# Seven last tiles of a mixture-of-experts stage with y buffers, pad rows and semaphores of their own

## The chip, the cores and the metric

The kernel runs on one core of a Trainium2 chip. What counts is the time of one execution in device microseconds (us), as the median of several runs. Five engines work side by side, each with its own queue of instructions: PE (TensorE, matrix products), DVE (VectorE), ACT (ScalarE), POOL (GpSimd) and SP (which only issues transfers here). They meet through semaphores alone. Transfers (DMAs) are issued by SP, ACT and POOL.

## The reference, cut to what matters

One layer of a model on 2 x 512 rows of 512 numbers: a cross-attention-like part, a local attention, and then a mixture of eight experts, each part added to its input. Only the last part is touched:

```
scores, chosen = softmax over the 2 largest of 8 gate values, per row
h   = relu(x @ W1[e] + b1[e])          # 512 -> 1024
y   = h @ W2[e] + b2[e]                # 1024 -> 512
out = x + sum over a row's two experts of score * y
```

There are 1024 rows and each picks two experts, so 2048 (row, expert) pairs are computed.

## The kernel before

The pairs are sorted by expert and packed into **slot tiles** of 128 rows. An expert's last tile may be part full, so up to 16 + 7 = 23 tiles can be needed (`SLOT_TILES`); at least 16 always are (`FULL_TILES`). How many are filled is known only on the chip, from the routing. With these inputs 19 are filled (tiles 0 to 18) and 4 are empty (tiles 19 to 22). Slots without a pair are **pads**: they point at 128 spare rows behind the 1024 real ones, both in `x3_rows` (the normed input in DRAM, read by the tiles) and in `sum_rows` (the result in DRAM, which begins as the layer's input).

Before the tiles comes the **routing**: DVE works through a chain of small operations (L1082 to L1180) that needs a few constants from POOL (L519 to L525, counted in `route_consts`) and ends in the tables `slot_token` (which row each slot holds), `tile_used` and others (L1155 to L1164) and, last, in the scores (L1166 to L1180). PE helps with small products, the last of them `cast_scores` (L1532), which stands ahead of its first work on tile 0 in its queue.

Then each tile t goes round the engines. POOL gathers its rows with an indirect DMA (`gather`, L527): it copies the tile's column of `slot_token` into `gather_at`, waits for that copy and issues. PE transposes the rows (`turn_x`), ACT and DVE split them into two parts, PE makes the first products (`up`), DVE adds b1, PE transposes (`turn_hidden`), ACT and DVE apply relu and split, PE makes the second products (`down`), DVE adds b2 into `y_sb` (`take_y`, L1204), ACT multiplies by the score (`give_y`, L763), and POOL adds the 128 rows into `sum_rows` with an indirect DMA that accumulates (`add_rows`, L543). Two adds may hit the same real row, so each add waits until the one of the tile before has landed (L550). The rounds are staggered: in round t of each engine's queue the products `up(t)`, the gathered rows of t+1 and `down(t-1)` stand together.

For an empty tile PE, ACT and DVE skip the products: they still wait for every semaphore of the tile, raise the next one by hand (`when_used` L540, `pass_tile` L786 and L1229) and still run `take_y`, `give_y` and the add, which then goes to pad rows.

SP loads weights and bias rows through all 23 tiles (L453 to L466) and then copies the first half of `sum_rows` to the output (L470); ACT copies the second half after its last tile (L830). Both wait until all 23 adds have landed (L468, L469, L828, L829). Earlier, while the attention part ends, SP stores the eight row blocks of the layer's input to `sum_rows` (L400), those of the normed input to `x3_rows` (L402), and one block of pads to each (L405, L406), among loads of the first expert's weights (L379).

Program order on POOL around the end: add of tile 18, gather of tile 22, then the adds of tiles 19, 20, 21 and 22 (L573 to L578).

## Time and profile before

| | us |
|---|---|
| median of 3 runs | 579.07 (577.1 to 579.89) |
| the profiled execution, its own time | 575.85 |
| its span in the trace | 574.1 |
| PE busy | 464.8 (81% of the span) |
| DVE busy | 342.2 (60%) |
| ACT busy | 210.0 (37%) |
| POOL busy | 154.2 (27%) |

The page of the profile divides the span into 40 slices; in the line of PE the busy share is near full from the tenth of the span on, falls where the routing runs, is full again for the filled tiles, and is next to nothing in the last three slices. The trace itself can be asked for every instruction with its start and length, for what ended the wait before it, and for the chain of work that ended last. Times below are us from the start of the span.

### The profile page before, as it was taken

What the parts mean: (1) busy time and instruction counts of PE and PEld (TensorE: products, weight loads), DVE (VectorE), ACT (ScalarE), POOL (GpSimd) and SP (SyncE); (2) the same over time, 40 slices, a digit from 0 to 9 for tenths busy, and PEclk for the clock granted to TensorE, in tenths of its full rate; (3) what the DMA queues carried; (4) which work ended last, traced back from release to release, by engine and by line L of the source; (5) the groups of instructions that cost most, each with busy time, mean ns of one, the idle gap of its engine ahead of it and who ended that gap; (6) DMA issues with size and microseconds to landing.
All of it is one profiled execution on the core that took longest, in us unless ns stands there. A gap on an engine that the chain in (4) does not pass through costs nothing.

```text
span 574.1 us, 10644 instructions
## 1 busy us (share of the span) xinstructions
PE 464.8 (81%) x3130; PEld 363.7 (63%) x3131; DVE 342.2 (60%) x512; ACT 210.0 (37%) x252; POOL 154.2 (27%) x177
## 2 busy tenths in 40 slices
PE   0786896999998999994289999999999999997100
PEld 0563555878765555873168888888888887785100
DVE  3939767684784777887766776662566637431010
ACT  0766553211115555433055444541444525221110
POOL 1538045000001222000212444353343433322321
PEclk9798988999999999995589999999999999998755
DMA  8950002000000000476267898985479867853645
GB/s 276 393 216 1 1 0 115 33 2 1 1 1 1 2 2 2 174 248 202 74 239 231 230 311 264 303 279 160 106 235 315 278 176 219 260 132 107 156 67 164
DMA packets 34500, 85.77 MB, mean 149 GB/s; under 512 B 4928, under 2 KB 4928, under 8 KB 34432
## 3 DMA queue, kind: packets, MB, share of 16 engines
q1 hardware_dynamic: 26608, 71.11, 35.1%
q0 software_dynamic: 5152, 12.06, 10.7%
q10 hardware_dynamic: 2704, 2.12, 1.4%
q8 instruction: 22, 0.36, 0.2%
q14 instruction: 14, 0.11, 0.1%
HBM read 74.54 MB, written 12.85 MB: 152 GB/s over the span
## 4 chain that ended last, share of the span: by engine, by line
PE 65%; DVE 15%; ACT 8%; DMA 5%; issue 4%; POOL 0%; POOLq 0%; PEldq 0%; SPq 0%; DVEq 0%; ACTq 0%
PE bank L1584 19%; PE head_banks L1610 18%; ACT probsT L724 5%; DVE neg_max L1011 4%; PE head_banks L1411 3%; PE head_banks L1437 3%; PE bank L1397 3%; PE head_banks L1629 3%; PE bank L1386 3%; PE bank L1306 2%; PE bank L1508 2%; DMA x_res<-in_x_dram 2%; DMA x_gath<-x_rows,gather_at 2%; DMA sum_rows<-y_sb,add_at 2%; PE head_banks L1558 2%
## 5 line engine op out<-in xcount | busy, mean ns | idle before, releaser
L1036 DVE TENSOR_TENSOR w_lo<-w_raw,w_hi 128x2048 f32 (+1 forms) x32 | 72.5, 2289 | 15.6 <-ACT w_hi L735 15.6
L1584 PE MATMUL bank<-w_hi,xT_hi 128*128 (+1 forms) x152 | 61.8, 407 | 4.1 <-issue 2.6
L1610 PE MATMUL head_banks<-w_hi,hT_hi 128*128 x152 | 61.7, 406 | 3.8 <-DVE hT_lo L1198 3.8
L767 ACT ACTIVATE y_sb<-y_sb,score_col 128x512 f32<-128x512 f32 x23 | 16.6, 723 | 129.8 <-DVE y_sb L1209 129.8
L735 ACT ACTIVATE w_hi<-w_raw 128x2048 f32 (+1 forms) x32 | 60.5, 1912 | 6.8 <-DMA w_raw<-in_L_ffn_W_dram 3.9
L1610 PE MATMUL head_banks<-w_hi,hT_lo 128*128 x152 | 60.1, 396 | 0.0
L1584 PE MATMUL bank<-w_lo,xT_hi 128*128 (+1 forms) x152 | 60.0, 395 | 0.0
L1610 PE MATMUL head_banks<-w_lo,hT_hi 128*128 x152 | 59.8, 393 | 0.0
L1209 DVE TENSOR_TENSOR y_sb<-head_banks,b_row 128x512 f32<-128x512 f32 x23 | 15.9, 692 | 59.5 <-PE head_banks L1610 40.8
L1011 DVE TENSOR_REDUCE neg_max<-head_banks 128x8 f32<-128x2048 f32 x16 | 36.7, 2292 | 20.1 <-PE head_banks L1411 20.1
L1584 PE MATMUL bank<-w_hi,xT_lo 128*128 (+1 forms) x152 | 47.4, 393 | 0.0
L515 POOL TENSOR_TENSOR oT_lo<-o_f,oT_hi 128x256 fp32r<-128x256 f32 x16 | 11.7, 731 | 124.0 <-DVE oT_hi L1048 124.0
L1198 DVE SCALAR_TENSOR_TENSOR hT_lo<-head_banks,hT_hi 128x512 fp32r<-128x512 f32 x38 | 24.5, 687 | 33.4 <-ACT hT_hi L759 33.4
L552 POOL DMA_INDIRECT sum_rows<-y_sb,add_at x23 | 36.8, 1601 | 24.6 <-POOL add_at L546 17.9
L534 POOL DMA_INDIRECT x_gath<-x_rows,gather_at x23 | 38.5, 1674 | 17.6 <-POOL gather_at L531 17.6
L724 ACT ACTIVATE probsT<-head_banks 128x2048 f32<-128x2048 f32 x16 | 30.0, 1877 | 34.5 <-PE head_banks L1441 34.5
L541 POOL COPY score_col<-slot_score 128x1 f32 (+1 forms) x23 | 4.1, 182 | 130.0 <-ACT y_sb L767 128.8
L1042 DVE RECIPROCAL sum_inv<-bank 128x256 f32<-128x256 f32 x16 | 28.1, 1758 | 18.1 <-PE bank L1456 18.1
L1191 DVE TENSOR_TENSOR h_sb<-bank,b_row 128x512 f32<-128x512 f32 x38 | 24.5, 686 | 20.3 <-PE bank L1584 14.8
L531 POOL COPY gather_at<-slot_token 128x1 int32 (+1 forms) x23 | 28.1, 1222 | 30.8 <-DVE slot_token L1153 23.1
L1584 PEld LDWEIGHTS bank<-w_hi,xT_hi 128*128 128x128 f32 x152 | 29.1, 191 | 10.7 <-issue 3.4
L1610 PEld LDWEIGHTS head_banks<-w_hi,hT_hi 128*128 128x128 f32 x152 | 28.9, 190 | 9.5 <-issue 4.0
(265 smaller groups left out, 977.5 us busy)
## 6 DMA issues: line engine op xcount, KB each, us to landing
w_raw<-in_L_ffn_W_dram SPq DMA_DIRECT2D x34, 1024.0 KB, 5.8
b_row<-in_L_ffn_b_dram SPq DMA_DIRECT2D x23, 512.0 KB, 5.2
b_row<-in_L_ffn_b_dram SPq DMA_DIRECT2D x23, 256.0 KB, 4.3
ctx_sb<-in_ctx_dram SPq DMA_DIRECT2D x2, 2048.0 KB, 19.2
wq_raw<-in_L_attn_w_qkv_dram SPq DMA_DIRECT2D x4, 768.0 KB, 18.3
sum_rows<-x_res SPq DMA_DIRECT2D x9, 256.0 KB, 4.6
x_res<-in_x_dram SPq DMA_DIRECT2D x2, 1024.0 KB, 9.1
x_rows<-x SPq DMA_DIRECT2D x8, 256.0 KB, 3.0
```

Of the source, the lines that this page charges most:

```text
L531: pool.tensor_copy(gather_at[r][:], slot_token[:, bass.ds(t, 1)]).then_inc(picked, 1)
L534: pool.indirect_dma_start(out=x_gath[:, r, :], out_offset=None, in_=x3_dram, in_offset=bass.IndirectOffsetOnAxis(ap=gather_at[r][:].bitcas ...
L552: pool.indirect_dma_start(out=sum_dram, out_offset=bass.IndirectOffsetOnAxis(ap=add_at[r][:].bitcast(U32), axis=0), in_=y_sb[:, r, :], in_ ...
L724: act.activation(probsT[:, n % 2].rearrange("p h a q -> p h (a q)"), head_banks[:], ACT.Exp, scale=HD ** -0.5).then_inc(exp_done, 1)
L735: act.activation(w_hi[:, bass.ds(base + q * QCOLS, QCOLS)], w_raw[:, q % 2, :], ACT.Copy).then_inc(hi_split, 1)
L1011: dve.tensor_reduce(neg_max[:, n % 2], head_banks[:].rearrange("p h (q k) -> p h q k", q=2), AX.X, ALU.max, negate=True).then_inc(max_take ...
L1036: dve.tensor_tensor(w_lo[:, bass.ds(base + q * QCOLS, QCOLS)], w_raw[:, q % 2, :], w_hi[:, bass.ds(base + q * QCOLS, QCOLS)].bitcast(F32), ...
L1042: own.then(dve.reciprocal(sum_inv[:, n % 2, :], banks[n % 2][:, WIN:]))
L1191: last = dve.tensor_tensor(h_sb[:, a * 512:(a + 1) * 512], banks[a], b1_row[:, r, a * 512:(a + 1) * 512], ALU.add)
L1198: last = dve.scalar_tensor_tensor(hT_lo[:, 4 * a:4 * a + 4, :].rearrange("p k t -> p (k t)"), banks[2 + a], 0.0, hT_hi[:, 4 * a:4 * a + 4, ...
L1584: last = pe.matmul(banks[a], x_part[:, k, :], w[:, bass.ds(s + k * H + a * 512, 512)], start=(k == 0 and x_part is xT_hi and w is w_hi), s ...
L1610: last = pe.matmul(banks[4], h_part[:, k, :], w[:, bass.ds(s + DC * H + k * D, D)], start=(k == 0 and h_part is hT_hi and w is w_hi), stop ...
```

## The change

- Tiles 16 to 22 get a buffer each, `y_late` (in place of the two turns of `y_sb`), so `take_y` no longer waits for an earlier add there, and `give_y` takes the score straight from `slot_score`.
- Each of them gets a semaphore of its own, `late_stored[k]`, and 128 pad rows of its own in `sum_rows`. A new table `slot_add` holds where each slot is added; a table `late_count` holds 32 for a filled tile and 16 for an empty one.
- A late add waits for its neighbour's semaphore to reach `late_count` of its own tile: 32 if it is filled, 16 if it is empty. The first 16 of each semaphore come from seven transfers of 32 bytes into a scrap buffer, issued by POOL among the routing constants.
- SP and ACT wait before their copies for the adds of tiles 0 to 15 and then, tile by tile, for `late_count[k]` (`wait_for_filled`), each value being read from SBUF into a register. SP waits for all adds after its copy is issued.
- SP stores eight blocks of pad rows to `sum_rows` where it stored one.
- The loops over tiles 15 to 20 on POOL, ACT, DVE and PE are written out tile by tile; late gathers and adds take their indices straight from the tables, with no copy before.

```
+        for k in range(LATE + 1):
+            sp.dma_start(sum_dram[T + k * P:T + (k + 1) * P, :], x_res[:, 0, :]).then_inc(x2_stored, 16)
...
+        def wait_for_filled(eng):
+            for r in range(2):
+                eng.wait_ge(y_stored[r], 16 * (FULL_TILES // 2))
+            for k in range(LATE):
+                count = eng.value_load(late_count[0:1, bass.ds(k, 1)], min_val=16, max_val=32)
+                eng.nop(nofuse=True)
+                eng.wait_ge(late_stored[k], count)
+                eng.nop(nofuse=True)
...
-            sp.wait_ge(y_stored[0], 16 * ((SLOT_TILES + 1) // 2))
-            sp.wait_ge(y_stored[1], 16 * (SLOT_TILES // 2))
+            wait_for_filled(sp)
             sp.dma_start(out[0], sum_dram[0:L, :]).then_inc(out_stored[0], 16)
+            for k in range(LATE):
+                sp.wait_ge(late_stored[k], 32)
...
+            pool.iota(late_place[:], [[1, TC]], base=-(FULL_TILES - 1), channel_multiplier=0, **exact).then_inc(route_consts, 1)
+            for k in range(LATE):
+                pool.dma_start(late_scrap[0:1, k, :], b_out[0:8].unsqueeze(0)).then_inc(late_stored[k], 16)
             pool.wait_ge(route_consts, 1)
             pool.iota(down8[:], [[-1, E]], base=E, channel_multiplier=0, **exact).then_inc(route_consts, 1)
...
+            def late_add(k):
+                t = FULL_TILES + k
+                if k > 0:
+                    before_it = pool.value_load(late_count[0:1, bass.ds(k, 1)], min_val=16, max_val=32)
+                pool.wait_ge(y_scaled, t + 1)
+                if k > 0:
+                    pool.wait_ge(late_stored[k - 1], before_it)
+                    pool.nop(nofuse=True)
...
+                pool.indirect_dma_start(out=sum_dram, out_offset=bass.IndirectOffsetOnAxis(ap=slot_add[:, t:t + 1].bitcast(U32), axis=0),
+                                        in_=y_late[:, k, :], in_offset=None, compute_op=ALU.add).then_inc(late_stored[k], 16)
...
+            for t in range(FULL_TILES + 3, SLOT_TILES):
+                late_gather(t)
+                late_add(t - 3 - FULL_TILES)
+            for k in range(LATE - 3, LATE):
+                late_add(k)
...
-            dve.wait_ge(route_consts, 6)
+            dve.wait_ge(route_consts, 7)
...
             dve.sem_inc(tables_ready, 1)
+            own.step(dve.tensor_scalar(late_count[:], tile_used[:, FULL_TILES:SLOT_TILES], 16, 16, ALU.mult, ALU.add))
+            own.step(dve.tensor_scalar(late_place[:], late_place[:], 0.0, float(P), ALU.max, ALU.mult))
+            own.join()
+            dve.sem_inc(late_ready, 1)
+            own.then(dve.scalar_tensor_tensor(pad_shift[:], slot_token[:], float(T), late_place[:], ALU.is_ge, ALU.mult))
+            dve.tensor_tensor(slot_add[:], pad_shift[:], slot_token[:], ALU.add).then_inc(adds_placed, 1)
```

The end of POOL's queue, before: the last round of the loop (gather of tile 21, add of tile 18; the loop's branch) and the rounds written out behind it (`slot_token` gives the indices by way of the copies L531 and L546).

```order
L534 DMA x_gath<-x_rows,gather_at_192 128x512 [waits picked]
L541 REGISTER_ALU [waits y_scaled]
L541 COPY score_col<-slot_score 128x1
L546 ISA [waits y_scaled]
L546 COPY add_at_189<-slot_token 128x1
L550 ISA [waits placed]
L552 DMA sum_rows<-y_sb,add_at_189 1152x512 [waits y_stored1]
L568 REGISTER_ALU
L568 COMPARE_AND_BRANCH
L531 COPY gather_at_191<-slot_token 128x1 [waits xg_turned]
L534 DMA x_gath<-x_rows,gather_at_191 128x512 [waits picked]
```

The same place now, from the gather of tile 21 to that of tile 22:

```order
L602 DMA x_gath<-x_rows,slot_token 128x512 [waits xg_turned]
L610 TENSOR_LOAD late_count
L610 ISA x2
L618 DMA sum_rows<-y_late,slot_add 2048x512 [waits y_scaled,late_stored1]
L602 DMA x_gath<-x_rows,slot_token 128x512 [waits xg_turned]
```

Between the add of tile 18 (L618) and the gather of tile 22 the copies and the loop's branch are gone; a read of `late_count` stands ahead of the add's wait.

The end of ACT's queue, before: the branch that closes tile 22, its scaling and the copy to the output.

```order
L767 ACTIVATE y_sb<-y_sb,score_col 128x512 [waits score_picked,y_added]
L810 UNCONDITIONAL_BRANCH [waits h_turned2,hT_hi_ready]
L767 ACTIVATE y_sb<-y_sb,score_col 128x512 [waits score_picked,y_added]
L830 DMA out_dram<-sum_rows 16x16384 [waits y_stored1,y_stored0]
L70 UNCONDITIONAL_BRANCH
```

And now, from the same branch to the second of the seven reads of `late_count` (each a TENSOR_LOAD and two ISA rows, behind the wait for the semaphore of the tile before):

```order
L872 UNCONDITIONAL_BRANCH [waits h_turned2,hT_hi_ready]
L821 ACTIVATE y_late<-y_late,slot_score 128x512 [waits scored,y_added]
L382 TENSOR_LOAD late_count [waits y_stored1,y_stored0]
L382 ISA x2
L382 TENSOR_LOAD late_count [waits late_stored0]
```

Seven such reads stand between the last scaling and the copy (L889 of the changed kernel), which waits for `late_stored6`. SP has the same seven ahead of its copy.

The routing constants on POOL, before:

```order
L520 IOTA token_tile 128x16
L521 IOTA token_row 128x1
L522 IOTA iota_175 128x128
L523 IOTA iota_tc 128x24
L525 IOTA down_177 128x8 [waits route_consts]
```

And now:

```order
L541 IOTA token_tile 128x16
L542 IOTA token_row 128x1
L543 IOTA iota_175 128x128
L544 IOTA iota_tc 128x24
L545 IOTA late_place 128x24
L547 DMA late_scrap<-in_L_attn_b_out_dram 1x8x1 x7
L549 IOTA down_177 128x8 [waits route_consts]
```

The seven small transfers stand ahead of the last constant that DVE waits for.

## Rows read from the trace of the kernel before

**Rows 1.** Chain that ended last, 533 to 575: start, us, what.

```profile
534.24 0.73 ACT y_sb L767
...
538.88 5.52 DMA x_gath<-x_rows,gather_at
...
555.22 4.53 DMA sum_rows<-y_sb,add_at
```

**Rows 2.** Timeline of POOL, 534 to 562: start, us, instruction, [idle before <-releaser].

```profile
536.32 1.61 POOL L552 DMA_INDIRECT sum_rows<-y_sb,add_at  x1 [0.90 <-POOL add_at L546]
...
538.88 1.01 POOL L534 DMA_INDIRECT x_gath<-x_rows,gather_at  x1 [0.75 <-POOL gather_at L531]
...
560.47 1.57 POOL L552 DMA_INDIRECT sum_rows<-y_sb,add_at  x1 [3.48 <-DMA sum_rows<-y_sb,add_at]
```

**Rows 3.** Timeline of DVE, 546 to 556.

```profile
547.17 0.69 DVE L1209 TENSOR_TENSOR y_sb<-head_banks,b_row 128x512 f32<-128x512 f32 x1 [8.47 <-PEq L1548]
551.92 0.69 DVE L1209 TENSOR_TENSOR y_sb<-head_banks,b_row 128x512 f32<-128x512 f32 x1 [4.06 <-PEq L1548]
554.99 0.69 DVE L1209 TENSOR_TENSOR y_sb<-head_banks,b_row 128x512 f32<-128x512 f32 x1 [2.38 <-PEq L1548]
```

**Rows 4.** Timeline of ACT and of its queue, 515 to 576.

```profile
555.72 0.72 ACT L767 ACTIVATE y_sb<-y_sb,score_col 128x512 f32<-128x512 f32 x1 [2.35 <-DVE y_sb L1209]
564.89 0.63 ACTq L830 DMA_DIRECT2D out_dram<-sum_rows  x1
```

**Rows 5.** Transfers by issuing line: engine, count, KB each, median us to landing.

```profile
w_raw<-in_L_ffn_W_dram SPq DMA_DIRECT2D x34, 1024.0 KB, 5.8
...
out_dram<-sum_rows ACTq DMA_DIRECT2D x1, 8.6
```

**Rows 6.** Lines of SP's queue, 505 to 575: ns min/median/max, first and last start.

```profile
L430 SPq TENSOR_LOAD <-tile_loads x5: 264/268/276, 511.8 to 548.4; - x5
...
L432 SPq TENSOR_LOAD <-tile_after x5: 262/268/276, 513.0 to 549.5; - x5
...
L436 SPq COMPARE_BRANCH  x5: 45/45/45, 513.7 to 550.2; - x5
```

**Rows 7.** Timeline of SP's queue, 515 to 576.

```profile
548.05 0.34 SPq L424 DMA_DIRECT2D b_row<-in_L_ffn_b_dram  x1
```

**Rows 8.** Timeline of DVE in the routing, 235 to 335.

```profile
266.69 0.22 DVE L1086 COPY logit<-head_banks 128x64 f32<-128x64 f32 x1 [0.23 <-PE head_banks L1494]
...
280.94 0.17 DVE L1162 TENSOR_SCALAR tile_next<-tile_e 1x24 int32<-1x24 f32 x1
...
281.33 0.17 DVE L1168 CAST score_part<-score 128x16 bf16<-128x16 f32 x1
...
285.30 0.23 DVE L1178 COPY slot_parts<-bank 128x72 f32<-128x72 f32 x1 [1.36 <-PE bank L1536]
```

**Rows 9.** Chain that ended last, 215 to 335.

```profile
281.27 4.05 DMA x_gath<-x_rows,gather_at
```

**Rows 10.** Timeline of POOL, 190 to 340.

```profile
256.94 0.14 POOL L525 IOTA down<- 128x8 f32 x1
...
287.47 0.97 POOL L534 DMA_INDIRECT x_gath<-x_rows,gather_at  x1 [0.75 <-POOL gather_at L531]
...
314.92 2.73 POOL L534 DMA_INDIRECT x_gath<-x_rows,gather_at  x1 [0.77 <-POOL gather_at L531]
...
325.83 2.90 POOL L531 COPY gather_at<-slot_token 128x1 int32 x1
```

**Rows 11.** Timeline of DVE beside the tiles, 235 to 335.

```profile
314.46 4.50 DVE L1036 TENSOR_TENSOR w_lo<-w_raw,w_hi 128x2048 f32 x2 [1.04 <-ACT w_hi L735]
```

**Rows 12.** Timeline of SP's queue and of ACT, 235 to 335.

```profile
235.00 0.45 SPq L406 DMA_DIRECT2D x_rows<-x_res  x1
...
250.75 1.90 ACT L735 ACTIVATE w_hi<-w_raw 128x2048 fp32r<-128x2048 f32 x1
```

**Rows 13.** Busy us by stretch: us, PE, PEld, DVE, ACT, POOL, clock, DMA share, GB/s.

```profile
239.00:242.00 3.00, 3.00 (x21) 2.65 (x20) 2.59 (x8) 0.37 (x3) 0.00 (x0) 1.00 0.18 59
```

## What the change does to the time: the prediction

> **What bounds the kernel now.** I read the slices of the page first: PE is near full up to the 37th slice, and the last three are almost empty. So the filled tiles are a matter of PE, which this change leaves alone, and the tail after them is a matter of who waits for whom. The chain that ended last tells the tail in order of time. The last real result, tile 18, is scaled by ACT from 534.24 on, so it is ready at 534.96 [rows 1]. From there to the end of the span at 574.1 nothing real is computed: 39 us go to one more real add, four empty tiles and the copy out.
>
> What to see in the rows of that tail. POOL issues the add of tile 18 at 536.32, and only behind it, at 538.88, the gather of tile 22 [rows 2]; it lands 5.52 later, at 544.40 [rows 1]. PE's round in which it skips `down` of tile 20 stands behind the transposes of tile 22's rows, so DVE's `take_y` of tile 20 comes at 547.17; those of tiles 21 and 22 follow at 551.92 and 554.99, each let go by PE's queue and not by an add [rows 3]. ACT begins the last scaling at 555.72 [rows 4]. Then the adds: that of tile 21 lands at 555.22 + 4.53 = 559.75, that of tile 22 waits for it and is issued at 560.47 [rows 1, 2], and when it has landed ACT issues its copy at 564.89 [rows 4]. The two copies go out together and ACT's lands after 8.6 [rows 5], at 573.49; 0.6 more to the end of the span. So between the last scaling and the copy lie 564.89 - 555.72 = 9.17 us of waiting for adds of pads, and that is what the change removes. It doesn't remove the rounds of the empty tiles: ACT's copy still stands behind tile 22 in its own queue.
>
> **The change part by part.**
>
> *Gather of tile 22.* A freed add starts 560.47 - 559.75 = 0.72 after its release [rows 1, 2]. With no copies and no loop branch ahead, the add of tile 18 should start near 534.96 + 0.1 + 0.72 = 535.8. It holds POOL for 1.61; the gather then starts at 537.4 if nothing lies between, or at 538.15 if the 0.75 that stands before each gather [rows 2] stays. Against 538.88 that is 0.7 to 1.5 earlier; I take the middle, 1.1. The bound on the bad side is 0. The read of `late_count` ahead of that add is done while POOL waits for tile 18 and costs nothing. As the rounds of tiles 20, 21 and 22 hang on this gather and on PE's queue alone, all of them shift with it, to 555.72 - 1.1 = 554.6 for the last scaling. Those of tiles 21 and 22 were written out without a loop before as well, so their steps (4.75 and 3.07, [rows 3]) hold for the new code.
>
> *The reads before the copy.* On SP two reads from SBUF into registers lie 549.5 - 548.4 = 1.1 apart for two, so 0.55 for one [rows 6]; with two more queue instructions of some 0.08 each a tile costs 0.7 to 0.75, and seven 5.1. I take that for ACT too; 0.85 each would make 6.0. All these semaphores are long raised by then, so this is pure queue time on the path that sets the end. I assume the queue runs on while the last scaling is being executed; if not, it costs its 0.72 more. So ACT's copy starts at 554.6 + 0.1 + 5.1 = 559.8, against 564.89: **-5.1**.
>
> *SP's copy.* SP issued its last load at 548.05 and was through its last branch at 550.2 [rows 6, 7]. It waits for `take_y` of tile 20, so it too shifts by 1.1, and 5.1 of reads later it starts its copy at about 554.3. That is 5.5 before ACT's, so the two copies no longer share the engines for most of their time. A lone transfer of 1 MB stands in the rows as the weight load, 5.8 from issue to landing; the pair took 8.6 [rows 5]. I take 5.8, as the nearest in size, and keep 8.6 as the other end: **-2.8**, or 0. The Trainium skill, page "DMA: Bandwidth & Descriptors", section "Issuing engines are not separate DMA queues", says that transfers from different engines run on the same 16 and interleave, which speaks for the lone copy being faster; its table of bandwidths has 6.15 us for 1 MB, an estimate here, and the sum by it would be 0.35 worse.
>
> *DVE in the routing.* Four small operations stand ahead of the scores. A pair with its join and increment takes 281.33 - 280.94 = 0.39 [rows 8]; two such pairs, the second not joined, make 0.7. PE's last product for the scores ends at 285.28, just before `slot_parts` at 285.30 [rows 8], and the first rows land at 281.27 + 4.05 = 285.32 [rows 9]. PE needs both before tile 0, and they come together, so the 0.7 is not covered: **+0.7**.
>
> *POOL in the routing.* One more constant and seven small transfers go in ahead of the last constant, which ended at 257.08 [rows 10]; DVE needs it at 266.67 [rows 8]. The slack is 9.6. No direct transfer from POOL stands in the trace. The nearest row is an indirect one of 128 rows, 0.97 [rows 10], 1.72 with the 0.75 before it; a transfer of 32 bytes should not cost more than the 0.97, so seven take 6.8 at most and are covered: 0. The other end is 1.72 each: 12.0 + 0.25 against 9.6, +2.7.
>
> *Pad stores.* SP issues seven more of 256 KB, at the 0.45 to 0.5 of the row at 235.00 [rows 12] some 3.5 us, and 1.84 MB move. From 239 to 242 the engines are busy 0.18 at 59 GB/s [rows 13], so full would be some 330 GB/s and the pads 5.6 us of it. The load behind them in SP's queue fills a quarter that ACT reads at 250.75 [rows 12], far behind. I take 0; the other end is +5.6, nothing hidden.
>
> The sum: -5.1 - 2.8 + 0.7 = **-7.2**. The span goes from 574.1 to 566.9, the profiled execution's own time from 575.85 to 568.65. The runs shown have a median 3.2 above that execution; taking the difference over, 579.07 - 7.2 = **571.9**.
>
> **The rivals.**
>
> *The tail is cut by less.* The lone copy takes 8.6 all the same, since what limits it is not the sharing (+2.8), POOL's gather starts no earlier (+1.1), and a read costs 0.85 (+0.9): -7.2 + 4.8 = -2.4, 576.7. For it: no row shows a copy from DRAM to DRAM alone. Against it: both copies together moved 2 MB in the 8.6 in which one would move 1.
>
> *POOL's transfers hold up the routing; this one ends slower.* Beside DVE's split of weights, which runs from 314.46 for 4.50 [rows 11], POOL's gather took 2.73 in place of 0.97, and a copy later 2.90 [rows 10]. The last split of the first expert's weights (L1080) stands in the stretch in which the seven transfers are made. If each took 2.90, POOL would be through at 257.2 + 20.3 + 0.1 = 277.6, 10.9 after DVE needs the constant: -7.2 + 10.9 = +3.7, 582.8. The change is slower than before once each takes more than (9.4 + 7.2) / 7 = 2.4. At 1.72 it would be -4.5. Against it: one split is half of those 4.50, 2.25 of the 9.6. The Trainium skill, page "SBUF — State Buffer", section "Who interferes with whom", says that a two-input operation of DVE keeps GpSimd from reading SBUF, not (as inferred there) from writing descriptors; by that the gather, which reads its indices, was held for its read, and a direct transfer, which reads none, is not held: the sum would stay at -7.2.
>
> *The pad stores are not hidden.* 5.6 more in the stage before the routing: -7.2 + 5.6 = -1.6, 577.5. For it: no row tells how such a burst shares the engines with the stores of x3, which ACT waits for. Against it: the load behind the pads is not read before 250.75 [rows 12], 11 us after the stretch of rows 13 begins.
>
> *More than forecast.* The gather comes 1.5 earlier and the copy lands in less than the load does, as nothing else moves by then (4.3, half the pair's 8.6 [rows 5], an estimate): -7.2 - 0.4 - 1.5 = -9.1, 570.0.
>
> **How the numbers follow.** Half a per cent, 2.9 us, is about what a measurement of this kernel can tell from no change. Forecast 0.66, all of it faster. Less of the tail 0.12 (0.09 within, 0.03 faster). POOL's transfers 0.10 (0.02 faster, 0.04 within, 0.04 slower). Pad stores 0.07 (0.05 within, 0.02 slower if they also delay the stores behind them). More 0.05. Together faster 0.76, same 0.18, slower 0.06. The range runs from 568.5, the case of more with the spread of the runs (some 1.5 to either side), to 577.0, which takes in the case of less; beyond it lie most of POOL's case and half of that of the pads.
>
> **What would show it.** In the profile of the changed kernel: the gather of tile 22 issued 2.5 to 3.2 after ACT's last real scaling ends (3.9 before); seven reads of `late_count` in ACT's and SP's queues, 0.7 to 0.75 apart; SP's copy about 5 us ahead of ACT's, and ACT's landing in about 6; the chain of waits ending through ACT's copy and no longer through an add of pads; `route_consts` not what DVE's first copy in the routing waits for; first products of tile 0 later by 0.7. I am wrong if the copy out still takes 8 us, if DVE waits for POOL ahead of `logit`, or if ACT's products of the x3 stage wait for a transfer for longer than before.

## The result, and the profile after

The changed kernel takes 568.94 us, the median of 4 runs (566.58 to 570.13), against 578.09 for the kernel before in the same comparison (4 runs, 576.14 to 579.89): a ratio of 0.985, with a 95% interval from 0.981 to 0.989. That is 8.8 us less (6.5 to 11.2): 1.5%, clear of noise. The forecast was 571.9, faster, in a range from 568.5 to 577.0. The profiled execution of the changed kernel took 569.26, with a span of 567.2; a second one, from a later comparison, has a span of 567.4.

The stretch that the change was about comes first. ACT's and SP's instructions at the end, in the timeline of the changed kernel (start, us, engine, line, instruction, idle time before it):

```profile
536.10 0.72 ACT L821 ACTIVATE y_late<-y_late,slot_score 128x512 f32<-128x512 f32 x1 [11.00 <-DVE y_late L1273]
...
555.77 0.72 ACT L821 ACTIVATE y_late<-y_late,slot_score 128x512 f32<-128x512 f32 x1 [2.15 <-DVE y_late L1273]
560.93 0.62 ACTq L889 DMA_DIRECT2D out_dram<-sum_rows  x1
```

```profile
555.65 0.62 SPq L489 DMA_DIRECT2D out_dram<-sum_rows  x1
```

The first row is the scaling of tile 18, the second that of tile 22. From the one to the other it took 21.48 us before [rows 1, 4] and 19.67 now; from there to ACT's copy 9.17 before [rows 4] and 5.16 now. SP's copy stands 5.28 ahead of ACT's. What lies in the 5.16, by line in ACT's queue (count, ns min/median/max, first and last start):

```profile
L382 ACTq TENSOR_LOAD <-late_count x7: 272/279/913, 555.8 to 559.7; - x7
```

Seven reads, from 555.8 on, so they run beside the scaling. Then the copies themselves, by issuing line (us from issue to landing):

```profile
out_dram<-sum_rows SPq DMA_DIRECT2D x1, 6.1
out_dram<-sum_rows ACTq DMA_DIRECT2D x1, 5.8
```

Both took 8.6 to 8.7 before, SP's issued 0.12 behind ACT's [rows 4, 5]; SP's line of the kernel before, its issue and its landing:

```profile
565.01 0.62 SPq L470 DMA_DIRECT2D out_dram<-sum_rows  x1
```

```profile
out_dram<-sum_rows SPq DMA_DIRECT2D x1, 8.7
```

And POOL's adds of tiles 18 to 22, with the gather of tile 22 among them:

```profile
537.63 1.58 POOL L618 DMA_INDIRECT sum_rows<-y_late,slot_add  x1 [9.80 <-ACT y_late L821]
539.52 1.00 POOL L602 DMA_INDIRECT x_gath<-x_rows,slot_token  x1 [0.30 <-issue]
541.40 1.58 POOL L618 DMA_INDIRECT sum_rows<-y_late,slot_add  x1 [0.89 <-ACT y_late L821]
549.66 1.57 POOL L618 DMA_INDIRECT sum_rows<-y_late,slot_add  x1 [6.68 <-DMA sum_rows<-y_late,slot_add]
554.39 1.55 POOL L618 DMA_INDIRECT sum_rows<-y_late,slot_add  x1 [3.16 <-DMA sum_rows<-y_late,slot_add]
557.25 1.55 POOL L618 DMA_INDIRECT sum_rows<-y_late,slot_add  x1 [1.32 <-ACT y_late L821]
```

The gather is issued 3.42 after the scaling of tile 18 begins (4.64 before [rows 1, 2]). The adds of empty tiles go out when their own scaling is done: that of tile 21 (554.39) 0.77 after ACT ends at 553.62, and the other three within 0.76 to 0.80, although the profile puts it down to a transfer that had landed before.

Where the time went, stage by stage, for every profiled execution. **x3** runs from DVE's first `x_res` addition (before 230.83, after 230.15) to its copy `logit`; **routing** from there to PE's first transposes of tile 0; **ACT's copy** is its start counted from the scaling of tile 18; **land** is what SP's and ACT's copy took; **tail** runs from that scaling to the end of the span. Us, except the ratio of medians to the kernel before and its 95% interval.

| kernel | x3 | routing | ACT's copy | land SP / ACT | tail | ratio (95%) |
|---|---|---|---|---|---|---|
| before | 35.86 | 18.67 | 30.65 | 8.7 / 8.6 | 39.86 | |
| after | 36.99 | 19.09 | 24.83 | 6.1 / 5.8 | 31.10 | 0.985 (0.981 to 0.989) |
| after_again | 36.74 | 19.10 | 24.25 | 6.3 / 6.0 | 30.71 | 0.985 (0.981 to 0.989) |
| pair | 36.66 | 19.09 | 23.97 | 7.4 / 5.9 | 33.03 | 0.990 (0.987 to 0.993) |
| wait_all | 36.74 | 19.07 | 25.32 | 8.8 / 8.9 | 34.65 | 0.990 (0.987 to 0.993) |
| chained | 36.76 | 19.09 | 24.43 | 5.8 / 7.6 | 35.97 | 0.991 (0.987 to 0.994) |
| reads_early | 36.77 | 19.09 | 20.06 | 6.9 / 8.3 | 31.99 | 0.983 (0.979 to 0.986) |
| gather_ahead | 36.90 | 19.08 | 22.18 | 8.5 / 7.5 | 32.33 | 0.982 (0.977 to 0.987) |
| pads_moved | 35.85 | 19.10 | 24.21 | 6.4 / 5.8 | 30.53 | 0.984 (0.979 to 0.988) |
| tables_moved_again | 37.05 | 18.38 | 25.36 | 6.1 / 6.0 | 31.87 | 0.984 (0.979 to 0.988) |
| skip_adds | 36.70 | 19.09 | 23.87 | 5.7 / 6.0 | 30.26 | 0.979 (0.975 to 0.982) |
| skip_adds_reads_early | 36.88 | 19.09 | 19.88 | 5.8 / 5.9 | 26.29 | 0.975 (0.970 to 0.979) |
| all_four | 35.86 | 18.37 | 18.23 | 6.1 / 7.8 | 26.38 | 0.971 (0.967 to 0.974) |

What is missing to the span is its start (230.2 to 233.0) and the tiles up to number 18 (247.6 to 250.8); the differences there go with no edit (chained has 247.60 and all_four 250.01), so they count as scatter from execution to execution. The changed kernel itself shows this: its two executions have 249.87 and 248.25 there. Behind a pause of PE of some 3 us, the clock granted for its last products is 0.50 of full (the level of 1.2 GHz) from 526 to 532 and 0.85 from 532 to 534 in the one, 0.57 from 528 to 532 and full (2.4 GHz) from 532 to 534 in the other. From before to after the stages make x3 +1.13, routing +0.42 and tail -8.76, together -7.2; with start and tiles the two spans differ by 6.9. The medians differ by 9.15, and the interval of the difference (6.5 to 11.2) holds both. The 2 us in between are in no trace: the traced execution of before is one of that kernel's shortest.

### The profile page after: what moved, and what is told of

It is laid out like the page before. It is cut to its first block, busy times and chain, and to the rows that moved or that the text cites. A ratio compares the mean times of both kernels' runs of the same rounds, so it can differ in the third digit from the quotient of the medians.

```text
span 567.2 us, 10494 instructions
## 1 busy us (share of the span) xinstructions
PE 468.6 (83%) x3130; PEld 366.5 (65%) x3131; DVE 342.4 (60%) x516; ACT 210.2 (37%) x252; POOL 144.8 (26%) x164
## 4 chain that ended last, share of the span: by engine, by line
PE 51%; DVE 19%; ACT 10%; DMA 8%; issue 6%; SPq 2%; PEldq 1%; ACTq 0%; POOLq 0%; DVEq 0%; POOL 0%
PE bank L1650 13%; PE head_banks L1676 13%; ACT probsT L777 5%; DVE neg_max L1070 4%; DMA w_raw<-in_L_ffn_W_dram 4%; DVE w_lo L1095 4%; PE head_banks L1477 3%; PE head_banks L1503 3%; PE bank L1463 3%; ACT w_hi L788 3%; PE bank L1452 3%; PE bank L1372 2%; PE head_banks L1695 2%; DMA x_res<-in_x_dram 2%; DMA x_rows<-x 1%
## 5 line engine op out<-in xcount | busy, mean ns | idle before, releaser
L829 ACT ACTIVATE y_sb<-y_sb,score_col 128x512 f32<-128x512 f32 x16 | 11.6, 724 | 88.1 <-DVE y_sb L1277 88.1
L1676 PEld LDWEIGHTS head_banks<-w_hi,hT_lo 128*128 128x128 f32 x152 | 29.1, 191 | 6.4
L1650 PEld LDWEIGHTS bank<-w_hi,xT_lo 128*128 128x128 f32 x152 | 29.1, 192 | 6.3
L1676 PEld LDWEIGHTS head_banks<-w_lo,hT_hi 128*128 128x128 f32 x152 | 29.3, 193 | 5.7
L1650 PEld LDWEIGHTS bank<-w_lo,xT_hi 128*128 128x128 f32 x152 | 29.2, 192 | 5.5
L558 POOL DMA_INDIRECT x_gath<-x_rows,gather_at x16 | 28.7, 1793 | 12.2 <-POOL gather_at L555 12.2
```

What stands on the lines that cost most here:

```text
L558: pool.indirect_dma_start(out=x_gath[:, r, :], out_offset=None, in_=x3_dram, in_offset=bass.IndirectOffsetOnAxis(ap=gather_at[r][:].bitcas ...
L1650: last = pe.matmul(banks[a], x_part[:, k, :], w[:, bass.ds(s + k * H + a * 512, 512)], start=(k == 0 and x_part is xT_hi and w is w_hi), s ...
L1676: last = pe.matmul(banks[4], h_part[:, k, :], w[:, bass.ds(s + DC * H + k * D, D)], start=(k == 0 and h_part is hT_hi and w is w_hi), stop ...
```

## The experiments

Each is the changed kernel with one edit, unless said otherwise; the times beside it are those of the changed kernel in the table. after_again, pair, wait_all and chained ran side by side, so their medians compare; the others ran beside the kernel before alone, and only their ratios to it compare.

### The changed kernel once more

> The changed kernel as it is, as the base of the others. Theory (the sum of the prediction with the terms of the first trace: ACT's copy 4.0 earlier, its landing 2.8 shorter, pads +1.1, tables +0.6, slower clock in the last products about +1): a span of 566 to 568 us and a ratio to the kernel before of 0.984 to 0.990. Rival (the median's 9 us hold a gain that the trace does not show): a ratio of 0.984 with a trace that again shows only some 7 us, so that the rest lies outside the span or in how the executions of before scatter.

569.42, ratio 0.985 again. The stages repeat within 0.6, and this is the yardstick for the rest: 0.4 in the tail tells nothing, 2 does. The ratios' intervals reach about 0.4% to either side, so verdicts on smaller edits rest on the stages. The span is 6.7 below that of before, so the rival, that the medians' gain is larger than the traces show, isn't excluded: the 11 executions of before beside this one have spans from 574.1 to 579.5, and the one trace of before, at 574.1, stands at their low end.

### Both copies at the same time

```
+            sp.wait_ge(y_scaled, SLOT_TILES)
             wait_for_filled(sp)
```

> SP's copy waits until tile 22 is scaled, so that both copies go out together again, some 5 us later for SP; nothing else is changed. Theory (sharing makes a copy slow): both start at about 561 to 562, each lands after 8.6 in place of 5.8 to 6.1, and the span grows by 3.0 to 4.0 us against the changed kernel. Rival (a copy's time hangs on what else moves in DRAM then, the adds of the pads, and not on the other copy): each lands after about 6, and the span grows by 1 us or less.

The tail is 1.9 to 2.3 longer and the median 2.4 above that of the changed kernel beside it. The issues, from the timelines of ACT's and SP's queue, and the landings by issuing line:

```profile
558.74 0.62 ACTq L890 DMA_DIRECT2D out_dram<-sum_rows  x1
```

```profile
559.96 0.62 SPq L490 DMA_DIRECT2D out_dram<-sum_rows  x1
```

```profile
out_dram<-sum_rows SPq DMA_DIRECT2D x1, 7.4
out_dram<-sum_rows ACTq DMA_DIRECT2D x1, 5.9
```

The copies were 1.2 apart and not together, so each took less than the 8.6 expected; but from the first issue (558.74) to the last landing (559.96 + 7.4 = 567.36) it is 8.6 for 2 MB, as with the pair of before (8.8). So the price of a copy hangs on how long the other runs beside it; the adds of pads are nearly over by then (the last lands at 559.86). The Trainium skill, page "DMA: Bandwidth & Descriptors", section "Issuing engines are not separate DMA queues", says that transfers started by different engines run on the same 16 DMA engines and interleave. The 5.9 and 7.4 here, against 8.7 and 8.6 for two begun together, agree.

### The copies wait for all adds

```
-                count = eng.value_load(late_count[0:1, bass.ds(k, 1)], min_val=16, max_val=32)
-                eng.nop(nofuse=True)
-                eng.wait_ge(late_stored[k], count)
-                eng.nop(nofuse=True)
+                eng.wait_ge(late_stored[k], 32)
```

> Both copies wait for all seven late adds (32 each, constants, no reads of late_count ahead of the copies); the empty adds still do not wait for a neighbour. Theory (the gain comes from copies that do not wait for adds of pads): both copies start together when the add of tile 22 has landed, at about 561.7, and land after 8.6: the span is 570 to 571.5, 3 to 4 us more than the changed kernel, but 3 us less than the kernel before. Rival (freeing the empty adds from one another is where the gain is): the span is within 1 us of the changed kernel.

The tail is 3.6 to 3.9 longer, the median 2.9 above. ACT's copy starts only 0.5 to 1.1 later than in the changed kernel, because the adds of pads, no longer chained, land early; what is lost is the distance between the copies:

```profile
560.47 0.62 ACTq L886 DMA_DIRECT2D out_dram<-sum_rows  x1
```

```profile
out_dram<-sum_rows SPq DMA_DIRECT2D x1, 8.8
out_dram<-sum_rows ACTq DMA_DIRECT2D x1, 8.9
```

So waiting for filled tiles only is worth about 3, and nearly all of it comes from SP's copy going ahead, not from ACT's going earlier.

### The adds wait for one another again

```
-                    before_it = pool.value_load(late_count[0:1, bass.ds(k, 1)], min_val=16, max_val=32)
...
-                    pool.wait_ge(late_stored[k - 1], before_it)
+                    pool.wait_ge(late_stored[k - 1], 32)
```

> Every late add waits for its neighbour's landing again (32, a constant), the copies still wait for filled tiles only. Theory: no change, a span within 1 us of the changed kernel, since with the copies freed only the last wait of SP hangs on the empty adds, and the chain of four adds ends at about 563 to 565, before the copy. Rival (the unchained adds matter): the add of tile 22 lands after the copies, at 568 or later, and the span grows by 2 us or more.

Here the theory fell and its rival stood. No copy waits for these adds, and ACT's copy starts no later, yet the tail is 4.9 to 5.3 longer and the median 2.7 above. The end is now with the adds: SP waits for all of them, and POOL closes the program with a drain of its own queue, which ends some 2 us after its last add has landed. An add of the chain that ended last (start, us, what), POOL's timeline, SP's waits (total, count, longest), and the closing line of the program (count, ns min/median/max, first and last start):

```profile
553.53 7.58 DMA sum_rows<-y_late,slot_add
```

```profile
561.83 1.55 POOL L616 DMA_INDIRECT sum_rows<-y_late,slot_add  x1 [6.75 <-DMA sum_rows<-y_late,slot_add]
```

```profile
SPq L491 <- DMA sum_rows<-y_late,slot_add: 12.7, 2, 6.6
```

```profile
L71 POOLq DRAIN  x1: 7888/7888/7888, 561.6 to 561.6; - x1
...
L71 SPq DRAIN  x1: 7/7/7, 567.6 to 567.6; - x1
```

The add of tile 21 begins 0.39 ahead of SP's copy, runs beside it (and in its last 3 us beside ACT's) and takes 7.58, where it took 4.53 before, with no copy under way [rows 1]; the add of tile 22 waits for it and lands behind both copies, at 567.2. SP is through its waits at 567.6, POOL's drain at 561.6 + 7.9 = 569.5, and the span ends at 569.7. Both halves of the change are needed: with either undone about 3 of the 9 us go.

### The counts read earlier

SP reads its seven counts ahead of its last waits, ACT two tiles before the end; the waits then use the registers.

```
+        def read_counts(eng):
+            eng.wait_ge(late_ready, 1)
+            return [eng.value_load(late_count[0:1, bass.ds(k, 1)], min_val=16, max_val=32) for k in range(LATE)]
...
-                count = eng.value_load(late_count[0:1, bass.ds(k, 1)], min_val=16, max_val=32)
...
+                if t == SLOT_TILES - 2:
+                    act_counts = read_counts(act)
```

> The seven counts are read into registers earlier, ahead of tile 21 in ACT's and SP's queues, where both wait anyway; ahead of the copies only the waits are left. Theory (the reads are pure queue time on the path to the end, 5 us as the prediction took them): ACT's copy starts 1 to 1.5 after its last scaling begins in place of 5.2, and the span shrinks by 3.5 to 4.5 us. Rival (another wait stands right behind the reads, the landing of the last add or the sharing of the copies): the span shrinks by less than 1.5 us.

The reads are gone from the path: ACT's copy starts 0.46 after the last scaling, not 5.16.

```profile
553.81 0.72 ACT L825 ACTIVATE y_late<-y_late,slot_score 128x512 f32<-128x512 f32 x1 [2.78 <-DVE y_late L1279]
554.27 0.61 ACTq L895 DMA_DIRECT2D out_dram<-sum_rows  x1
```

But the tail is 31.99, no shorter than the 30.7 to 31.1 of the changed kernel. SP's waits, how long the last three adds into `sum_rows` and the copies from it took, and the closing line:

```profile
SPq L495 <- DMA sum_rows<-y_late,slot_add: 11.7, 2, 10.4
```

```profile
DMA to landing us min/median/max: 6.0/8.3/10.6
```

```profile
L71 POOLq DRAIN  x1: 10850/10850/10850, 555.1 to 555.1; - x1
...
L71 SPq DRAIN  x1: 7/7/7, 564.1 to 564.1; - x1
```

The copies now run beside the last adds for longer; of these three the slowest takes 10.6 (6.1 in the changed kernel), and the copies are slower too (6.9 and 8.3). ACT's copy has landed at 554.27 + 8.3 = 562.6; the adds keep SP until 564.1 and POOL's drain until 555.1 + 10.9 = 566.0, next to the end at 566.2. The end passed from ACT's copy to the adds of pads; a gain of over 4 in the start of the copy was given back whole.

### The gather of tile 22 ahead of the add of tile 18

```
-            for t in range(FULL_TILES + 3, SLOT_TILES):
+            late_gather(FULL_TILES + 3)
+            for t in range(FULL_TILES + 4, SLOT_TILES):
                 late_gather(t)
-                late_add(t - 3 - FULL_TILES)
-            for k in range(LATE - 3, LATE):
+                late_add(t - 4 - FULL_TILES)
+            for k in range(LATE - 4, LATE):
```

> From tile 20 on POOL issues each gather one add earlier, so that the gather of tile 22 stands ahead of the add of tile 18 and not behind it. Theory (the empty rounds of PE, DVE and ACT hang on that gather until 544.7): it lands before 536, take_y of tile 20 comes at 543 to 544.5 in place of 547.4, and ACT's copy and the end move by 3 to 4.5 us. Rival (the rounds are bound by the engines' own hops, about 4.5 us a tile): take_y of tile 20 moves by less than 1.5 us.

The rounds of the empty tiles do come earlier: the last scaling stands 17.01 after that of tile 18 (551.88 - 534.87), against 19.1 to 19.7. The end does not: the copies take 8.5 and 7.5, SP waits for the adds, and POOL's drain ends last (553.1 + 13.8 = 566.9 of 567.2). The add of tile 22 takes 11.4. Why it and the copies slow each other so much more than in the changed kernel is not shown: it begins 0.97 behind SP's copy (1.60 there), and ACT's copy 4.65 behind SP's (5.28 there).

```profile
SPq L491 <- DMA sum_rows<-y_late,slot_add: 11.7, 2, 9.4
```

```profile
L71 POOLq DRAIN  x1: 13811/13811/13811, 553.1 to 553.1; - x1
```

### Empty tiles add nothing

POOL reads the count of each late tile and issues the add only where it is 32; SP's last wait for all adds falls away with it.

```
+                with pool.If(before_it == 32):
+                    pool.indirect_dma_start(out=sum_dram, out_offset=bass.IndirectOffsetOnAxis(ap=slot_add[:, t:t + 1].bitcast(U32), axis=0),
+                                            in_=y_late[:, k, :], in_offset=None, compute_op=ALU.add).then_inc(late_stored[k], 16)
...
-            for k in range(LATE):
-                sp.wait_ge(late_stored[k], 32)
```

> POOL issues no add for an empty tile (a branch on late_count), and SP no longer waits for all late adds at the end, only for the filled ones ahead of its copy; the rest as in the changed kernel. Theory (the adds of pads and the copies share the transfer engines, but the end hangs on ACT's copy here): from the scaling of tile 18 to the end takes 30 to 30.8 us, at most 1 less than the 30.7 to 31.1 of the changed kernel. Rival (the adds of pads set the end in the changed kernel too): 2 us or more less.

By itself it takes 0.4 to 0.8 from the tail, which is hardly more than scatter: the adds of pads were not the bound yet. How near they were is in the closing line of the changed kernel:

```profile
L71 POOLq DRAIN  x1: 8537/8537/8537, 557.0 to 557.0; - x1
...
L71 SPq DRAIN  x1: 7/7/7, 567.0 to 567.0; - x1
```

POOL's drain ends at 557.0 + 8.5 = 565.5, and SP, which waits for the copies, is through at 567.0: 1.5 to spare. The ratio, 0.979 against 0.985, falls by more than the tail does (some 3 us), but tables_moved below has 0.979 and 0.984 for one and the same code, so it can't be put down to the edit. ACT's copy starts 4.14 after the last scaling, 1.0 less than in the changed kernel, since all seven reads here take 0.27 to 0.28.

### Empty tiles add nothing, and the counts read earlier

The edits of reads_early and skip_adds together.

> The early reads of the counts again, now with no adds of empty tiles. Theory (in the run with early reads alone the gain was taken by SP's last wait, for an add of pads that landed 10 us after its issue because the copies were under way): from the scaling of tile 18 to the end takes 28 to 29.5 us, against 32.0 with the early reads alone and 30.9 in the changed kernel. Rival (the two copies, now closer to each other, take it all): 30.5 us or more.

The tail is 26.29, 5.7 less than with the early reads alone. Now it is the copies that SP waits for, and they take what a lone copy takes (ACT's timeline, SP's waits, issues, the closing line):

```profile
557.49 0.61 ACTq L894 DMA_DIRECT2D out_dram<-sum_rows  x1
```

```profile
SPq L495 <- DMA out_dram<-sum_rows: 8.6, 1, 8.6
```

```profile
out_dram<-sum_rows SPq DMA_DIRECT2D x1, 5.8
out_dram<-sum_rows ACTq DMA_DIRECT2D x1, 5.9
```

```profile
L71 POOLq DRAIN  x1: 4318/4318/4318, 558.3 to 558.3; - x1
...
L71 SPq DRAIN  x1: 7/7/7, 563.7 to 563.7; - x1
```

POOL's drain is through at 562.6, ahead of SP. This settles reads_early: the reads had cost their 4 to 5 us all along, and it was the adds of pads, beside the copies and with the drain behind them, that took the gain away. That SP's last wait went together with the adds doesn't change this, since in reads_early POOL's drain held the end to 566.0 without it.

### The pad stores behind those of x3

```
-                    for k in range(LATE + 1):
-                        sp.dma_start(sum_dram[T + k * P:T + (k + 1) * P, :], x_res[:, 0, :]).then_inc(x2_stored, 16)
+                    sp.dma_start(sum_dram[T:T + P, :], x_res[:, 0, :]).then_inc(x2_stored, 16)
...
+            for k in range(1, LATE + 1):
+                sp.dma_start(sum_dram[T + k * P:T + (k + 1) * P, :], x_res[:, 0, :]).then_inc(x2_stored, 16)
```

> Seven of the eight pad stores are issued after the last row block and the last load of that stage instead of after the first block. Theory (the pads held up a store of x3 that ACT waits for, the term of the prediction that was taken as 0): the first copy of the routing on DVE comes 0.8 to 1.3 us earlier against the end of the attention part than in the changed kernel, and the span shrinks by as much. Rival (the 1.1 us there are scatter from execution to execution): no difference within 0.3 us in that stretch.

The x3 stage is back at 35.85, which is that of before (35.86); in the kernels with the pads in their old place it is 36.66 to 37.05. In the changed kernel the eight stores stand in SP's queue ahead of the stores of x3 (SP's timeline), one of the stores of x3 is a link of the chain that ended last (second line), and ACT waits for it (ACT's timeline, third):

```profile
233.84 4.78 SPq L425 DMA_DIRECT2D sum_rows<-x_res  x8
```

```profile
242.21 8.17 DMA x_rows<-x
```

```profile
250.48 0.81 ACT L797 ACTIVATE x<-x_res,row_shift,rstd 128x512 f32<-128x512 f32 x1 [1.53 <-DMA x_rows<-x]
```

ACT's turn of `x` waits 1.53 for that store, since it overwrites the buffer the store reads. The store is issued 12.1 us after the stage begins, as before (11.9), but before it landed in 3.6 and here in 8.17: so the pads slowed its landing and not its issue. With the pads behind, the same instruction waits for DVE alone:

```profile
249.42 0.82 ACT L798 ACTIVATE x<-x_res,row_shift,rstd 128x512 f32<-128x512 f32 x1 [0.42 <-DVE row_shift L1133]
```

### The new tables behind the scores

The six lines that compute `late_count` and `slot_add` (in the diff of the change) move unaltered from ahead of the scores to behind `slot_score`. It ran twice: in the first run (ratio 0.979, 0.975 to 0.984) the profiled execution took 575.4, the longest of its six by 4.4, so the stages are read from the second.

> The four operations for late_count and slot_add stand behind the score table on DVE instead of ahead of it. Theory (they were uncovered, +0.6 to +0.7): from DVE's first copy of the routing to PE's transposes of tile 0 takes 18.6 to 18.7 us as in the kernel before, in place of 19.3, and the span shrinks by 0.6. Rival (the rows of tile 0 land late anyway, so the operations are covered): that stretch keeps its 19.3.

> The same edit as tables_moved: the four operations for late_count and slot_add stand behind the score table. Theory: from DVE's first copy of the routing to PE's transposes of tile 0 takes 18.3 to 18.7 us in place of 19.1, and the time shrinks by 0.4 to 0.8 us against the changed kernel. Rival (covered): 19.1 again.

The routing takes 18.38, 0.71 less than with the tables ahead, and 0.29 less than before the change. The rows that explain it are in PE's timelines, the last product for the scores and the first transposes, of the kernel before, of the changed one and of this one:

```profile
284.15 1.12 PE L1536 MATMUL bank<-cast_score,lo_hot 128*128 128x72 bf16 x16 [4.86 <-DVEq L1176]
285.36 1.12 PE L1558 MATMUL head_banks<-ident,x_gath 128*128 128x128 f32 x4
```

```profile
285.30 1.12 PE L1602 MATMUL bank<-cast_score,lo_hot 128*128 128x72 bf16 x16 [5.59 <-DVEq L1241]
286.23 1.10 PE L1624 MATMUL head_banks<-ident,x_gath 128*128 128x128 f32 x4
```

```profile
287.45 1.12 PE L1602 MATMUL bank<-cast_score,lo_hot 128*128 128x72 bf16 x16 [4.87 <-DVEq L1235]
288.38 1.09 PE L1624 MATMUL head_banks<-ident,x_gath 128*128 128x128 f32 x4
```

From DVE's `logit` to that product it is 17.46 before (284.15 - 266.69), 18.16 after (285.30 - 267.14) and 17.45 here (287.45 - 270.00): the tables cost 0.70. From the product to the transposes it is 1.21 before, and 0.93 in the two others: before, the transposes also waited for the rows, which landed at 285.32 [rows 9], 0.24 after the product would have let them go. That is why the stage is shorter here than before: POOL's first gather lands 3.5 after its issue (284.53 + 3.5 = 288.0, ahead of the transposes at 288.38), where it took 4.05 before [rows 9]. It takes 3.4 to 3.5 in the changed kernel too, so this part of the gain is none of this edit; what shortened it is open. The ratio of the second run, 0.984, doesn't tell 0.7 us from none.

### All four edits together

The edits of skip_adds_reads_early, gather_ahead, pads_moved and tables_moved in one kernel.

> Early reads, no adds for empty tiles, seven pad stores after the stage's last load, the tables behind the scores, and the gathers from tile 20 on one add earlier. Theory (each of them is on the path in its place): the stage before the routing is 0.9 shorter than in the changed kernel, the routing 0.4 to 0.7, and from the scaling of tile 18 to the end takes 25.5 to 27.5 us in place of 30.9; together 5 to 7 us less, a ratio to the kernel before of 0.972 to 0.978. Rival (the tail is bound by the copies from here on): 30 us there and 2 us less in all.

563.09 against 580.81 for the kernel before beside it: ratio 0.971 (0.967 to 0.974), the best of all, 1.4% below the changed kernel by the two ratios, and a little better than the 0.972 to 0.978 expected. Three stages have their part: x3 35.86, routing 18.37, tail 26.38. SP's copy, ACT's copy 1.55 behind it, and what SP waits for:

```profile
551.90 0.62 SPq L494 DMA_DIRECT2D out_dram<-sum_rows  x1
```

```profile
553.45 0.61 ACTq L896 DMA_DIRECT2D out_dram<-sum_rows  x1
```

```profile
SPq L496 <- DMA out_dram<-sum_rows: 8.7, 1, 8.7
```

ACT's copy starts 1.65 earlier in its tail than in skip_adds_reads_early, through the earlier gather, and takes 7.8 instead of 5.9 with SP's, 1.55 ahead, beside it for longer: 26.38 against 26.29. So the earlier gather gains nothing here either. From the first issue to the last landing it is 9.35, near the 8.6 to 8.9 of a pair: this end waits for 2 MB to be copied. With no adds for empty tiles the seven further blocks of pad rows and `slot_add` are no longer needed either; leaving them out wasn't tried.

## Why the prediction was right, and where a step was off

The forecast for the profiled execution was -7.2, and it came out at -6.6 in its own time (569.26 against 575.85), by way of the steps that were named. The medians fell by 9.15 because the profiled execution of before (575.85) lies at the low end of that kernel's runs, 2.2 below the median of 578.09 here; the forecast had carried over 3.2, its distance to the median known then, and the distance of after is 0.3 the other way. That was a choice about scatter, not about the kernel. That the three stages together again make -7.2 is luck in part: the pad stores, taken as nothing, cost 1.1, and as much came back because ACT's copy starts 0.7 and the end comes 0.1 earlier than forecast and the tables cost 0.3 less.

- **Gather of tile 22**: 1.1 earlier by forecast, within 0.7 to 1.5; measured 1.22 (4.64 to 3.42 after the scaling of tile 18 begins). The last scaling gained 1.81, more than the gather did, since its landing took 5.17 and not 5.52 [rows 1] and the step to the last `take_y` 2.87 and not 3.07 [rows 3].
- **The reads**: 5.2 from the last scaling to ACT's copy by forecast, 5.16 measured. The total came right by luck: a read was priced at 0.73, and where none is held up (skip_adds, chained) seven take 4.1 to 4.2, 0.6 each; here the second and the last took 0.64 and 0.91 instead of 0.28, which makes up the rest. In after_again, pair, gather_ahead and pads_moved, where adds are issued between the reads as here, the seven take 5.1 to 5.2; what holds some of them up is open. That the queue runs on beside the scaling was an assumption, and the first read, at 555.8 with 0.28, bears it out, and reads_early more so, where the copy itself is issued 0.46 after the scaling begins. Together ACT's copy comes 5.82 earlier in its tail; the term said 5.1.
- **The lone copy**: -2.8, measured -2.8 (8.6 to 5.8), with SP's copy 5.28 ahead where 5.5 was forecast. pair and wait_all show that it is the distance that does it. The estimate by the Trainium skill, page "DMA: Bandwidth & Descriptors", section "Bandwidth", was 6.15 for 1 MB, from a row for the busy time of loads into SBUF issued by GpSimd. The copies whose issues are 4.8 to 5.3 apart (after, after_again, pads_moved, tables_moved_again, skip_adds) took 5.7 to 6.4, so both prices hold and the measured 5.8 decides for ACT's here.
- **Tables on DVE**: +0.7, measured +0.42. The price was right (0.70), the cover was not: the step said that PE's last product and the first rows come together, read off the start of DVE's `slot_parts`, while the product itself would have let PE go 0.28 earlier (transposes at 285.36 where 284.15 + 0.93 = 285.08 was possible). Before, PE stood waiting for the rows that long, and the tables used it up.
- **Seven transfers on POOL**: 0, and 0 it is. They take 0.55 each, done at 260.26, and DVE's `logit`, ahead of which it waits for the constants, is at 267.14:

```profile
256.39 3.87 POOL L547 DMA_DIRECT2D late_scrap<-in_L_attn_b_out_dram  x7
```

The slower rival needed over 2.4 each, and it fell. But its condition never came about: DVE's splits of weights begin at 254.10 and 264.54 and last 2.28 each, so the seven transfers lie between them, as they do in every trace with the change. Whether a split would hold such a transfer, and with it what the Trainium skill, page "SBUF — State Buffer", section "Who interferes with whom", says of two-input operations of DVE (that they contend with what reads SBUF on GpSimd), no run here shows.

- **Pad stores**: taken as 0, measured +1.1. This is the step that failed. It looked at the load behind the pads in SP's queue, which by its reading ACT takes up only 11 us later, and not at the stores of x3 behind them in the same queue, which have no such slack: ACT waits for each before it may overwrite `x`. The rival "not hidden" had named those stores and priced the whole burst at 5.6; of these, 1.1 reach the path. One of the prediction's own signs of being wrong, ACT waiting longer for a transfer in x3, did show.

What the prediction did not see is how near the next bound was: the adds of pads share the engines with the copies, and POOL's drain follows them, 1.5 us ahead of the end. Before the change it had 7.1 to spare (560.2 + 6.56 = 566.8, with SP through at 573.9; the closing line of the kernel before):

```profile
L70 POOLq DRAIN  x1: 6562/6562/6562, 560.2 to 560.2; - x1
...
L70 SPq DRAIN  x1: 7/7/7, 573.9 to 573.9; - x1
```

It cost nothing in this change, but it ate what reads_early freed, and by its trace what gather_ahead freed as well, though no run has the earlier gather and late reads without the adds.

## What to carry to other kernels

When a transfer is moved off the path, look at what runs beside it then: two copies that start together cost each other what an earlier start saves, and work that nobody needs still takes its share of the engines and can end the kernel. Behind a burst of stores in a queue, look at every later transfer whose landing somebody waits for, the stores that free a buffer above all, not only at the loads. To tell whether an added step is covered, take the end of both things that the waiting engine needs, not the start of a third that follows one of them.

## What the runs showed of the hardware

- POOL's drain at the end of the program ends 1.8 to 2.0 after SP has seen the last add land where the adds end the kernel (567.6 and 569.5 in chained, 564.1 and 566.0 in reads_early, 565.1 and 566.9 in gather_ahead), and takes 4.2 to 4.3 where no add was issued for many us (skip_adds, skip_adds_reads_early, all_four). A transfer from POOL near the end costs more than its landing.
- Copies of 1 MB from DRAM to DRAM: 5.7 to 6.4 us when issued 4.8 to 5.3 apart; 8.6 to 8.9 each when issued within 0.12 of one another (before, wait_all). In between the first and the second took 5.9 and 7.4 at a distance of 1.2 (pair), 6.1 and 7.8 at 1.55 (all_four), 5.8 and 5.9 at 3.3 (skip_adds_reads_early). From first issue to last landing it is 8.6 to 8.9 up to a distance of 1.2, and 9.35 at 1.55.
- An accumulating add of 128 rows issued by POOL lands in 4.5 to 6.1 us in the tail of the changed kernel, but that of tile 19, issued 3.8 after that of tile 18 and while it is still under way, in 7.5 (8.1 in after_again), with no copy near; where it waits for tile 18's to land, in 5.6 (before) and 5.7 (chained). Beside the copies adds took 7.58 (chained), up to 10.6 (reads_early) and 11.4 (gather_ahead), and the copies beside these 5.8 to 8.5.
- A store of 256 KB took 8.17 to land 3.6 us after the issue of eight others of its size ended (242.21 after 233.84 + 4.78 = 238.62); with one such store in place of the eight, the same store took 3.6 in the kernel before.
